# The last item's gate products in two halves, with its elementwise steps behind them

## The diff under test

On TensorE the six products of item 79 are made per half of 256 columns, in `last_products(0)` and `last_products(1)`, with the turning of item 77's state between them. The z of half 1 goes to another bank of the ring (`ps_z[2]`, last held by item 77) than the z of half 0 (`ps_z[1]`). The steps on ScalarE and VectorE wait for their own half's products. ScalarE's list for item 79 becomes r0, tanh0, z0, z1, r1, tanh1 (it was r0, r1, tanh0, z0, tanh1, z1). VectorE's list becomes: result of 76, `t` of half 0, z product of 78, update of half 0, result of 77, `t` of half 1, update of half 1, the last results. It was: result of 76, result of 77, z product of 78, `t` of half 0, `t` of half 1, update of half 0, update of half 1, the last results.

```diff
--- before.py
+++ after.py
@@ -167,6 +167,7 @@
         h_hi_ready, h_lo_ready, y_ready = sem("h_hi_ready"), sem("h_lo_ready"), sem("y_ready")
         last_r, last_rhn, last_pre, last_n = sem("last_r"), sem("last_rhn"), sem("last_pre"), sem("last_n")
         last_diff, last_zdiff = sem("last_diff"), sem("last_zdiff")
+        last_r_done, last_hn_done, last_in_done, last_z_done = (sem(f"last_{name}_done") for name in ("r", "hn", "in", "z"))
         last_z = sem("last_z")
         last_h, last_out, last_y = sem("last_h"), sem("last_out"), sem("last_y")
@@ -185,6 +186,7 @@
         assert LEAVING[-2:] == [LAST - 1, LAST]
         LAST_BANKS = [ps_r, ps_hn]
         HALVES = [slice(0, COLS // 2), slice(COLS // 2, COLS)]
+        LAST_Z = [ps_z[LAST % Z_RING], ps_z[(LAST + 1) % Z_RING]]
         def part(t, i):
             return t[:, i * GRAPHS:(i + 1) * GRAPHS, :].rearrange("p g c -> p (g c)")
@@ -374,6 +376,41 @@
                 product(ps_in, v, 2, hl, True, True).then_inc(in_done, 1)
                 product(ps_z[k % Z_RING], v, 1, hl, False, True).then_inc(z_done, 1)
+            def half_product(ps, w, gate, hl, h, start, stop):
+                w_hi, w_lo = (w[:, i, gate * P:(gate + 1) * P] for i in (HI, LO))
+                nc.tensor.matmul(ps[:, h], w_hi, hl[:, HI, h], start=start, stop=False)
+                nc.tensor.matmul(ps[:, h], w_lo, hl[:, HI, h], start=False, stop=False)
+                return nc.tensor.matmul(ps[:, h], w_hi, hl[:, LO, h], start=False, stop=stop)
+
+            def last_products(i):
+
+                h, z, v, hl, agg = HALVES[i], LAST_Z[i], v_hl[L - 1], hT_hl[LAST_G], agg_hl[LAST % 2]
+                if i == 0:
+                    pe.wait_ge(h_lo_ready, KEPT_UP_TO[AT[LAST_G, L - 2]])
+                pe.wait_ge(zdiff_ready, LAST - Z_RING + 1 + i)
+                half_product(z, whh_hl, 1, hl, h, True, False)
+                if i == 0:
+                    pe.wait_ge(r_ready, LAST)
+                else:
+                    half_product(z, v, 1, agg, h, False, True).then_inc(last_z_done, 1)
+                    pe.wait_ge(last_r, 1)
+                half_product(ps_r, whh_hl, 0, hl, h, True, False)
+                if i == 0:
+                    pe.wait_ge(agg_lo_ready, ITEMS)
+                half_product(ps_r, v, 0, agg, h, False, True).then_inc(last_r_done, 1)
+                if i == 0:
+                    pe.wait_ge(rhn_ready, LAST)
+                else:
+                    pe.wait_ge(last_rhn, 1)
+                half_product(ps_hn, whh_hl, 2, hl, h, True, True).then_inc(last_hn_done, 1)
+                if i == 0:
+                    pe.wait_ge(pre_n_ready, LAST)
+                else:
+                    pe.wait_ge(last_pre, 1)
+                half_product(ps_in, v, 2, agg, h, True, True).then_inc(last_in_done, 1)
+                if i == 0:
+                    half_product(z, v, 1, agg, h, False, True).then_inc(last_z_done, 1)
+
             def v_product(layer):
                 if layer in LATE_V:
                     take_x_bank(pe, "v", layer)
@@ -393,6 +430,7 @@
             def output_last():
+                pe.wait_ge(last_r, 2)
                 for i in range(2):
                     pe.wait_ge(last_h, i + 1)
                     for b in (2 * i, 2 * i + 1):
@@ -413,13 +451,14 @@
             for step in range(ITEMS):
                 if step - 3 in PE_EXITS:
                     output(step - 3)
-                from_h(step)
-                if step + 1 < ITEMS:
+                if step < LAST:
+                    from_h(step)
                     aggregate(step + 1)
+                    from_agg(step)
                 else:
+                    last_products(0)
                     output(LAST - 2)
-                from_agg(step)
-                if step == LAST:
+                    last_products(1)
                     output(LAST - 1)
                     output_last()
                 for layer, at in LATE_V.items():
@@ -457,15 +496,15 @@
                 nc.scalar.activation(n_sb[k % 2][:, :], t_sb[k % 2][:, :], ACT.Tanh, bias=bih[:, 2:3],
                                      scale=unscale[:, 0:1]).then_inc(n_ready, 1)
-            def last_sigmoid_r():
-                act.wait_ge(r_done, ITEMS)
-                for h in HALVES:
-                    nc.scalar.activation(r_sb[LAST % 2][:, h], ps_r[:, h], ACT.Sigmoid, bias=bsum[:, 0:1],
-                                         scale=unscale[:, 0:1]).then_inc(last_r, 1)
+            def last_sigmoid_r(i):
+                h = HALVES[i]
+                act.wait_ge(last_r_done, i + 1)
+                nc.scalar.activation(r_sb[LAST % 2][:, h], ps_r[:, h], ACT.Sigmoid, bias=bsum[:, 0:1],
+                                     scale=unscale[:, 0:1]).then_inc(last_r, 1)
             def last_sigmoid_z(i):
-                act.wait_ge(z_done, ITEMS)
-                nc.scalar.activation(z_last[:, HALVES[i]], ps_z[LAST % Z_RING][:, HALVES[i]], ACT.Sigmoid, bias=bsum[:, 1:2], scale=unscale[:, 0:1]).then_inc(last_z, 1)
+                act.wait_ge(last_z_done, i + 1)
+                nc.scalar.activation(z_last[:, HALVES[i]], LAST_Z[i][:, HALVES[i]], ACT.Sigmoid, bias=bsum[:, 1:2], scale=unscale[:, 0:1]).then_inc(last_z, 1)
             def mask_left():
@@ -528,11 +567,12 @@
                 if 0 <= step - 2 < ITEMS:
                     h_high(step - 2)
                 if step == LAST:
-                    last_sigmoid_r()
+                    last_sigmoid_r(0)
                     last_tanh(0)
                     last_sigmoid_z(0)
+                    last_sigmoid_z(1)
+                    last_sigmoid_r(1)
                     last_tanh(1)
-                    last_sigmoid_z(1)
                     mask_left()
                 if step < LAST:
                     sigmoid_z(step)
@@ -642,11 +682,11 @@
             def last_pre_n(i):
                 h = HALVES[i]
                 dve.wait_ge(last_r, i + 1)
-                dve.wait_ge(hn_done, ITEMS)
+                dve.wait_ge(last_hn_done, i + 1)
                 dve.wait_ge(n_ready, LAST - 1)
                 nc.vector.scalar_tensor_tensor(out=t_sb[LAST % 2][:, h], in0=ps_hn[:, h], scalar=bhn[:, 0:1],
                                                in1=r_sb[LAST % 2][:, h], op0=ALU.add, op1=ALU.mult).then_inc(last_rhn, 1)
-                dve.wait_ge(in_done, ITEMS)
+                dve.wait_ge(last_in_done, i + 1)
                 dve.wait_ge(last_rhn, i + 1)
                 nc.vector.tensor_tensor(t_sb[LAST % 2][:, h], ps_in[:, h], t_sb[LAST % 2][:, h],
                                         ALU.add).then_inc(last_pre, 1)
@@ -733,11 +773,11 @@
                     agg_low(step + 1)
                 if step == LAST:
                     result(LAST - 3)
+                    last_pre_n(0)
+                    zdiff(LAST - 1)
+                    last_update(0)
                     result(LAST - 2)
-                    zdiff(LAST - 1)
-                    last_pre_n(0)
                     last_pre_n(1)
-                    last_update(0)
                     last_update(1)
                     last_result(0)
                     last_result(1)
```

## What the kernel has to compute

```python
h = relu(layernorm(x))
for l in range(5):
    m = h @ weight[l]
    agg[b, j] = sum_i A[b, i, j] * m[b, i]
    gi, gh = agg @ w_ih.T + b_ih, h @ w_hh.T + b_hh
    r, z = sigmoid(gi_r + gh_r), sigmoid(gi_z + gh_z)
    n = tanh(gi_n + r * gh_n)
    h = (1 - z) * n + z * h
out = x + h * mask
```

## Baseline

| what | value |
|---|---|
| median of three runs | 386.06 us |
| the profiled execution's own time | 386.05 us |
| span of the profile | 384.1 us |
| mean granted clock of TensorE | 0.986 |
| TensorE (PE) busy | 361.1 us, 94% |
| VectorE (DVE) busy | 309.7 us, 81% |
| GpSimd (POOL) busy | 311.9 us, 81% |
| ScalarE (ACT) busy | 280.2 us, 73% |
| share of the chain that ended last | PE 75%, DVE 12% |

### Profiler output for the unedited kernel

The page is one execution under the profiler, slowest core; times in us unless marked ns, Lnnn a source line. Parts: engine busy times, 40 slices in busy tenths (PEclk is TensorE's granted clock), DMA queues, the critical chain, the costliest instruction groups (busy, mean ns, idle before and its releaser), DMA issues.

```text
span 384.1 us, 6468 instructions
## 1 busy us (share of the span) xinstructions
PE 361.1 (94%) x2128; PEld 183.8 (48%) x2128; DVE 309.7 (81%) x615; ACT 280.2 (73%) x421; POOL 311.9 (81%) x281
## 2 busy tenths in 40 slices
PE   6587799999999999999999999999999999999992
PEld 5233344555555554555555555555555555555550
DVE  3999887787877898998878888698776857767896
ACT  3355587788877877778787787868787787877763
POOL 2347989999989999989899898898798687878663
PEclk9699999999999999999999999999999999999997
DMA  8592385429443529275692565817283247734243
GB/s 235 130 232 39 75 99 105 97 44 189 84 109 57 110 35 210 32 140 81 104 170 49 108 94 100 120 18 120 55 122 73 51 87 98 123 70 69 49 69 102
DMA packets 163776, 37.98 MB, mean 99 GB/s; under 512 B 144928, under 2 KB 163616, under 8 KB 163744
## 3 DMA queue, kind: packets, MB, share of 16 engines
q1 hardware_dynamic: 162496, 36.60, 52.3%
q10 hardware_dynamic: 1248, 0.99, 0.9%
HBM read 12.40 MB, written 4.19 MB: 43 GB/s over the span
## 4 chain that ended last, share of the span: by engine, by line
PE 75%; DVE 12%; DMA 3%; issue 3%; POOL 2%; SPq 2%; ACT 2%; DVEq 0%; POOLq 0%
PE ps_r L341 8%; PE ps_r L340 8%; PE ps_r L339 8%; PE ps_z L341 7%; PE ps_z L340 7%; PE ps_z L339 7%; PE ps_agg L333 4%; PE ps_agg L334 4%; PE ps_hn L339 4%; PE ps_hn L341 4%; PE ps_hn L340 4%; PE ps_in L341 4%; PE ps_in L340 4%; PE ps_in L339 4%; DVE ps_x L573 2%
## 5 line engine op out<-in xcount | busy, mean ns | idle before, releaser
L800 POOL TENSOR_TENSOR hT<-n,d 128x512 f32<-128x512 f32 x79 | 100.5, 1272 | 39.0 <-DVE d L605 39.0
L794 POOL TENSOR_TENSOR d<-hT,n 128x512 f32<-128x512 f32 x79 | 102.3, 1295 | 2.6 <-ACT n L457 2.6
L457 ACT ACTIVATE n<-t,bih,unscale 128x512 f32<-128x512 f32 x79 | 64.2, 813 | 38.6 <-DVE t L599 38.6
L585 DVE TENSOR_TENSOR agg_hl<-ps_agg,agg_hl 128x512 f16<-128x512 f32 x80 | 54.8, 686 | 42.6 <-ACT agg_hl L440 42.1
L807 POOL TENSOR_TENSOR hT_hl<-hT,hT_hl 128x512 f16<-128x512 f32 x64 | 74.0, 1157 | 5.1 <-ACT hT_hl L489 4.8
L440 ACT CAST agg_hl<-ps_agg 128x512 f16<-128x512 f32 x80 | 46.7, 584 | 25.6 <-PE ps_agg L334 25.2
L444 ACT ACTIVATE r<-ps_r,bsum,unscale 128x512 f32<-128x512 f32 x79 | 61.5, 779 | 4.6
L593 DVE SCALAR_TENSOR_TENSOR t<-ps_hn,bhn,r 128x512 f32<-128x512 f32 x79 | 59.1, 748 | 7.0 <-ACT r L444 5.8
L450 ACT ACTIVATE ps_z<-ps_z,bsum,unscale 128x512 f32<-128x512 f32 x79 | 59.3, 751 | 7.3 <-PE ps_z L341 6.7
L599 DVE TENSOR_TENSOR t<-ps_in,t 128x512 f32<-128x512 f32 x79 | 54.7, 692 | 8.2
L605 DVE TENSOR_TENSOR d<-ps_z,d 128x512 f32<-128x512 f32 x79 | 53.9, 682 | 1.1 <-POOL d L794 1.0
(11 more groups left out here) (109 smaller groups left out, 692.3 us busy)
## 6 DMA issues: line engine op xcount, KB each, us to landing
x_in<-in_x SPq DMA_DIRECT2D x16, 256.0 KB, 3.4
adj_in<-in_adj SPq DMA_DIRECT2D x16, 256.0 KB, 4.2
x_block<-in_x SPq DMA_DIRECT2D x48, 64.0 KB, 2.5
out<-x_block SPq DMA_DIRECT2D x48, 64.0 KB, 2.0
nat<-hT_hl SPq DMA_TRANSPOSE x64, 3.3
out<-x_in SPq DMA_DIRECT2D x2, 256.0 KB, 2.4
wt<-in_weight_t ACTq DMA_DIRECT2D x1, 320.0 KB, 4.9
hT_hl<-nat SPq DMA_TRANSPOSE x16, 3.2
```

Of the source, the lines that this page charges most:

```text
L457: nc.scalar.activation(n_sb[k % 2][:, :], t_sb[k % 2][:, :], ACT.Tanh, bias=bih[:, 2:3], scale=unscale[:, 0:1]).then_inc(n_ready, 1)
L794: nc.gpsimd.tensor_tensor(d_sb[k % 2][:, :], hT[g][:, :], n_sb[k % 2][:, :], ALU.subtract).then_inc(diff_ready, 1)
L800: nc.gpsimd.tensor_tensor(hT[g][:, :], n_sb[k % 2][:, :], d_sb[k % 2][:, :], ALU.add).then_inc(h_ready, 1)
```

## Expected

VectorE's list in its order, not TensorE, was taken to bound the end; 0.5 - 0.25 + 0.2 + 0.75 = 1.2 us later, plus 0.1 to 0.2 us of collision, gave 387.4 us, between 386.7 and 388.2.

## Timing with the edit

Change in run time: +0.5%.

The change makes the kernel slower: 387.88 us (median of 8 runs, 386.85 to 388.35) against 385.94 us for the kernel before (8 runs, 384.88 to 386.48), a ratio of 1.005 with a 95% interval of 1.0034 to 1.0066. That is 1.9 us. The profiled execution took 388.35 us, with a span of 386.3 us against 384.1; busy times over the whole span hardly moved (VectorE 310.6 us after, 309.7 before; TensorE 362.2 after, 361.1 before).

What follows compares the result with a forecast made beforehand.

Steps and rivals of the forecast that it cites:

- TensorE no longer binds there, and VectorE does: At the kernel's end, TensorE is busy 0.46 and 0.68 us of stretches of 2.20 and 3.00, VectorE 1.99 and 2.86.
- the finer grain costs nothing: At the kernel's end, halving TensorE's products for item 79 was claimed to add no time on this path.
- The first opening: After item 76's result, VectorE waits for the first half's r, where item 77's result used to fill in: 0.5 us lost.
- 0.25 us of an older wait that goes: VectorE's former wait for GpSimd's difference of item 78 was claimed to disappear, giving back 0.25 us.
- The early sigmoid: ScalarE's sigmoid for the first half's r starts at 373.10, not 373.57, giving r at about 373.7.
- The update that waits about 0.2 us for tanh and z: The first half's update on VectorE was claimed to wait about 0.2 us for ScalarE's tanh and z.
- The second opening: Behind the second half's t, VectorE waits for a tanh with nothing left to fill the time: some 0.75 us.
- The collision with GpSimd: GpSimd's update of item 78 runs beside the first half's update on VectorE: 0.1 to 0.2 us, up to 0.7.
- the collision in the last state's sum: The last state's sum, 0.83 us beside GpSimd's two adds of item 78, was claimed to stay so.
- The strongest case for a faster end: Earlier sigmoid and first half pay fully, last-sum collision goes, later tanh hides: about 385.3 us; chance of faster 0.04.

## Review

### Why the prediction was right, and which of its terms was mis-sized

**The main cause.** The kernel is 1.9 us slower (387.88 us against 385.94) because the changed order of VectorE's list, not the halving of the products, sets the end. With the products of before and only the lists of ScalarE and VectorE in the changed order the kernel took 388.25 us; with the halved products and the lists of before it took 386.59 us against 385.91, a ratio of 1.0007 (0.9995 to 1.002). In the traces, the stretch from the start of item 76's result to the start of the last state's sum, both on VectorE, grew by 1.99 us, from 6.93 to 8.92: by 1.10 us of waits, in sum, that the old order hid, and by 0.89 us of one VectorE instruction that was held up by GpSimd.

Those two runs moved both lists at once. That VectorE's is the one that matters is shown by two repairs of the changed kernel that left ScalarE's list alone: GpSimd's sum for item 78 held back until the first half was done, and the result of item 77 put behind the second half's `t`. Together they took 1.59 of the 1.99 us off that stretch, and the kernel took 386.71 us, 1.2 of the 1.9 us less.

**That TensorE no longer binds there, and VectorE does: right for the changed kernel.** It was read from stretches where TensorE was busy for 0.46 of 2.20 us and VectorE for 1.99. Finishing a half's products sooner could help only where VectorE waited for them. That the finer grain costs nothing was right only within the changed order: with the lists of before, the halved products made VectorE wait for TensorE in two places, +0.42 and +0.20 us, where the old 0.24 us wait for GpSimd went away.

**The first opening, forecast at 0.5 us, and 0.25 us of an older wait that goes: right in kind and nearly in size.** The first half's `t` now stands where the result of item 77 used to fill the time until r is there. It started 0.38 us later than an instruction without a wait would have, and 0.24 us of the wait for GpSimd went. The early sigmoid does what it is for: with whole products in the changed order VectorE idled 0.89 us there, with the halved ones 0.30.

**The update that waits about 0.2 us for tanh and z: right,** 0.14 and 0.07 us.

**The second opening, forecast at 0.75 us: right.** The old order ran the two halves of each step one behind the other, so that one half's work hid the other's tanh. The new one finishes the first half before it begins the second, and behind the second `t` nothing is left: 0.76 us. Putting the result of item 77 behind that `t` started the next step 0.75 us earlier.

**The collision with GpSimd, forecast at 0.1 to 0.2 us, at most 0.7: this term was mis-sized.** It cost 0.89 us, beyond even the upper figure; the 0.7 us above the forecast are more than all by which 1.99 exceeds the forecast's 1.35 us. That it would fall on the first half's update was foreseen, and so was that the collision in the last state's sum stays: 0.83 us before and after. The trace of before had what was needed to size it. The last state's sum took 0.83 us beside GpSimd's adds, the first half's sum 0.42 us without them (at 377.83), so such an overlap is not a slight slowing.

In the changed kernel VectorE's product with z began at 375.95, 0.51 us behind GpSimd's sum of item 78 (375.44), and ended at 377.26, 0.28 us behind that sum's end at 376.98. The same 0.28 us stands in all seven traces wherever one of these steps met a running instruction of GpSimd: before the change, the first of GpSimd's adds took 0.93 us from 378.71 and so ended at 379.64, and the last state's sum ended at 379.92. So VectorE's instruction behaves as if held until GpSimd's has ended, with 0.28 of its 0.42 us left to do. Its price is what is left of GpSimd's instruction, less 0.14 us: here 1.03 - 0.14 = 0.89 us. It goes the other way too: GpSimd's sum, begun 0.01 us behind VectorE's difference of 0.42 us, took 1.54 us and not 1.26. Holding that sum back until the first half was done gave 0.42 us for the product, and 387.18 us for the kernel.

The Trainium skill states the rule ("SBUF — State Buffer", sections "SBUF: two separate sides" and "Who interferes with whom"): a VectorE instruction with two inputs in SBUF contends with a GpSimd instruction that reads SBUF, and the one that starts first makes the other wait for its whole length. The trace agrees, 1.31 us against 0.42; and the masked adds with one input in PSUM took 1.12 us beside GpSimd's sum as without it.

**The total.** 387.4 us was forecast in a range of 386.7 to 388.2, and 387.88 us measured: against a gain of nothing and a loss of 1.2 us from the order, plus a small collision, the runs show 1.1 us from the order and 0.89 from the collision. That the time stayed inside the range although the collision was larger than its largest allowance owes something to luck: the terms of the order came 0.1 us smaller, and the eight runs of the kernel before gave 385.94 us where the forecast had counted from 386.06. The strongest case for a faster end needed the collision in the last state's sum gone and the second tanh hidden. The two repairs together hid the tanh and removed the 0.89 us, and the kernel took 386.71 us against 386.0 of before (ratio 1.0022, 1.0003 to 1.0041). No run removed the collision in the last sum; it cost 0.55 us there (0.97 against 0.42). Without it the time would be 386.71 - 0.55 = about 386.2 us, an estimate and not a measurement, which is no faster than before either.

### What to carry to other kernels

Before splitting an engine's work to deliver it earlier, look whether the engine that consumes it is idle at that place; if it is full, the split only changes its order, and an order that finishes one half before it starts the other loses the work that used to hide each hand-over. For each step that is moved, list what GpSimd runs at the new place: an elementwise step with both inputs in SBUF is to be costed with the rest of GpSimd's instruction in front of it (less 0.14 us for the sizes measured here), not with a few per cent. And compare variants of a tail by a distance inside it, since the whole end shifted by up to 1 us between the traces; but look also at what lies behind that distance, where the run with both repairs had 0.14 us of a longer last sum and 0.1 us of slower transposes.

### What the runs showed that was not expected

- Two VectorE instructions can meet the same pair of GpSimd instructions. With the result of item 77 moved behind the second `t`, VectorE's steps met GpSimd's two adds at 379.87 and both took 0.83 us, where in the changed kernel only the last sum did. The second 0.41 us came out of the 0.75 us gained.
- The last two transposes on TensorE took 0.59 us together before and 0.69 us after. The granted clock fell from 1.00 (2.4 GHz) to 0.50 (1.2 GHz) while the transposes of before were running; in the changed kernel it was already 0.50 through all of them. The windows of before, then of the changed kernel (length; busy time of PE, PEld, DVE, ACT, POOL; granted clock, DMA, GB/s):

```profile
379.97:380.27 0.30, 0.30 (x2) 0.20 (x2) 0.30 (x2) 0.00 (x0) 0.30 (x1) 0.74 0.00 0
380.27:380.56 0.29, 0.29 (x2) 0.00 (x0) 0.17 (x1) 0.00 (x0) 0.23 (x1) 0.50 0.00 0
```

```profile
382.15:382.50 0.35, 0.35 (x2) 0.28 (x2) 0.35 (x2) 0.00 (x0) 0.35 (x1) 0.50 0.00 0
```

  TensorE had been idle for 3.87 us ahead of the transposes in the changed kernel, and for 1.22 us ahead of those of before. With both repairs it was idle for only 1.48 us, and the transposes took 0.69 us all the same, at a clock of 0.50, so the idle time just ahead of them does not decide it alone. It is 0.1 us beside the 1.99 us of the stretch.
- The tail behind the last masked add, from its start to the end of the span, is not of fixed length. It was 386.3 - 382.88 = 3.4 us in the changed kernel, where the 256 KB store of item 78 was issued at 382.71, 0.17 us ahead of the last masked add. In five other traces, that of before among them, the store was issued 0.03 to 0.17 us ahead and the tail was 3.4 to 3.5 us. With the result of item 77 behind the second `t`, and nothing else changed, that store went out at 381.49, 1.03 us ahead of the last masked add, and the tail was 385.4 - 382.52 = 2.9 us. The store's issue was not varied by itself, so this stays a reading and not a finding. It would help to account for the 0.65 us of the median in that run where the last sum came only 0.35 us earlier.
